# Stacking the first token tile alone, masks ahead of the turn, Silu for the result gate and a halved last result in an attention and expert kernel

## The chip, the cores and the metric

The kernel runs on one core of one Trainium2 chip. A core has five engines with a queue of instructions each: TensorE (PE, with its weight loads shown apart as PEld), VectorE (DVE), ScalarE (ACT), GpSimd (POOL) and SyncE (SP), which here issues all DMAs. Engines meet at semaphores only. The metric is the device time of one execution in microseconds; lower is better.

## The reference

The input is x of shape (2, 1024, 128) in fp32. With xn = layernorm(x), an attention block gives s and a block of experts gives y, and the result is x + s * silu(y):

```python
xn = _layernorm(x, axis=-1)
s = attention(xn)          # s = xn + global(rmsnorm(xn)); s = s + local(rmsnorm(s))
g = _silu(experts(xn))     # 8 experts, 4 chosen per token, gate and up of 256, down to 128
x = x + s * g
```

Both attentions have 16 query heads and 4 key heads of 8 numbers, with rotary positions and normalised queries and keys. The global one is causal over 1024 tokens, the local one looks back over 32.

## The kernel before

There are two batches of 1024 tokens, in eight tiles of 128 tokens each. A half batch is four tiles (HT = 4). Half batches are numbered qh: 0 and 1 are the first and second half of batch 0 in the global attention, 2 and 3 those of batch 1, and 4 to 7 the same halves in the local attention.

`schedule()` writes out one list of steps. Each engine's block walks through that list and issues its own part of every step, so an engine's queue has the order of the list, and so has SP's queue of DMAs. A step such as ("Q", 0, "split") is a piece of the chain that makes queries and keys of half batch 0: statistics, norm, transposition of x, two projections, rotation, then "split" and "copies" (VectorE) and "turn" (SP).

"split" writes each rotated number as an fp16 high part and an fp16 rest into the tile `stk` (L1154, L1155), for all four token tiles in one instruction each. "copies" repeats both parts into two further places (four instructions, L1159 and L1160) and raises `s_stk`. In "turn", SP waits for `s_stk` and issues four transposing DMAs (L479), one for each token tile t, from `stk` into `qkT`; each raises its own semaphore `s_turn[t]`.

The global attention runs over units (b, t, kt): queries of tile t against keys of tile kt, the diagonal kt = t first. For each unit TensorE makes scores (`scores`, L668), ScalarE exponentials of 2 x 1024 columns (L897), and two steps later TensorE multiplies by the values (L681). At the end of a token tile VectorE evacuates the sum (L1232). In a diagonal unit eight small products write the causal mask into the banks first (`hide`, L653). Before them TensorE waits for `s_turn[t]`. Units 0, 1, 3 and 6 are the diagonals of tiles 0 to 3; unit 10 is the diagonal of tile 4, the first of half batch 1.

Ahead of unit 0 stand eight filler products (`keep_busy`, L586, KEPT_BUSY = 8), whose result nothing reads. They write into the bank that unit 0 takes over.

The tile `vb` of the local attention must be zero before values are put into it. Two DMAs of 1 MB each do that from the zeroed `kz`; SP issues them in step G of unit CLEARED = 2 (L459), behind the turn of half batch 0.

After the attention comes the stage of the experts: gate and up products (L800), Silu on ScalarE (L925), two VectorE steps (L1271, L1274) and the down product (L828), which sums over all experts of 512 tokens in the bank Y. The local attention lies between these steps. After each of the four groups of 512 tokens `y_back` copies Y into `yT` (ScalarE, L931), TensorE turns it into the bank LO (L836), ScalarE takes tanh of the half of it (L939), and VectorE multiplies (tanh + 1) by LO (L1282), which is twice silu. `result` multiplies by one half and the attention (L1292), adds x (L1293), and SP stores 512 tokens (L513). For the last group all of this stands at the end with nothing beside it.

Of the kernel before, what the change touches and what calls it, by code (L numbers as in the profile page):

```python
# [18 lines left out]
B, S, D = 2, 1024, 128  # L19
# [32 lines left out]

KEPT_BUSY = 8
CLEARED, BANDED = 2, 9

# [165 lines left out]
def gated_attention_moe_kernel(nc, hidden, n1, n2, g_wq, g_kvd, g_ku, g_vu, g_wo, l_wq, l_wk, l_wv, l_wo,  # L221
# [8 lines left out]
    with ctx:  # L230
# [105 lines left out]
        def chain_bank(step):  # L336

            return SIDE if step < NU + 2 else TURN

        def q_banks(qh):  # L340

            if qh == 0:
                return [bank(0), bank(1), bank(2)]
            return [SIDE if qh < 6 else LO] * 3
# [66 lines left out]
        s_yt = sem("y_transposed")  # L411
        s_yth = sem("y_tanh")
        s_yd = sem("y_times_tanh")
        s_out = sem("result_ready")
# [6 lines left out]
        def _(sp):  # L421
# [47 lines left out]
            def qkv(qh, k):  # L469

                q, h = divmod(qh, 2)
                b, ph = STAGES[q]
                if k == "turn":
                    sp.wait_ge(s_stk, qh + 1)
                    if qh == 0:
                        sp.wait_ge(s_zero, 3)
                    for t in range(HT):
                        at = (h * HT + t) * 128
                        sp.dma_start(qkT[:, b, :, at:at + 128], stk[:, t * HEADS:(t + 1) * HEADS, :, :].rearrange("p a b d -> p (a b d)"),  # L479
                                     transpose=True).then_inc(s_turn[h * HT + t], 16)  # L480
# [29 lines left out]
            def result(g):  # L510
                b, c = divmod(g, NCH)
                sp.wait_ge(s_out, g + 1)
                sp.dma_start(out[b, c * CH:(c + 1) * CH, :].rearrange("(t p) d -> p t d", p=128),  # L513
                             YS[c].rearrange("p (t d) -> p t d", d=D)).then_inc(s_st, 16)

            steps = {"Q": qkv, "G": global_step, "R": router, "F": ffn, "O": result}
            for kind, *args in SCHEDULE:
                if kind in steps:
                    steps[kind](*args)
            sp.wait_ge(s_st, B * NCH * 16)  # L520


        @block.tensor
        def _(pe):
# [111 lines left out]
            def scores(u):  # L636

                b, t, kt = UNITS[u]
                if kt == t:
                    pe.wait_ge(s_turn[t], 16 * (b + 1))  # L640
                if u == 0:
# [20 lines left out]
                if kt == t:  # L662
                    for part in range(2):
                        pe.wait_ge(s_half, 2 * (b * T + t) + part + 1)
                        hide(2 * part + 1, 0)
                        hide(2 * part, 1)
                for c in range(KVH):
                    last = nc.tensor.matmul(banks[c], kT[32 * c:32 * c + 32, b, kt * 128:(kt + 1) * 128],  # L668
                                            qT[32 * c:32 * c + 32, b, :, t * 128:(t + 1) * 128], start=kt != t, stop=True, skip_group_check=True)
                    if c % 2 == 1:  # L670
                        last.then_inc(s_sc, 1)
# [158 lines left out]
            def y_back(g, k):  # L830
                if k == 1:
                    pe.wait_ge(s_ys, g + 1)
                    value_bank_evacuated()
                    results_out[0] = g + 1
                    for i in range(CH // 128):
                        last = nc.tensor.transpose(LO[:, i * 128:(i + 1) * 128], yT[:, i * 128:(i + 1) * 128], ident)  # L836
                    last.then_inc(s_yt, 1)

# [8 lines left out]
        def _(act):  # L847
# [80 lines left out]
            def y_back(g, k):  # L928
                if k == 0:
                    act.wait_ge(s_dn, (g + 1) * E * IT)  # L930
                    nc.scalar.activation(yT[:, :], Y, ACT.Copy).then_inc(s_ys, 1)  # L931
                else:
                    c = g % NCH
                    act.wait_ge(s_yt, g + 1)
                    if g == 0:
                        act.wait_ge(s_cw, B)
                    if c == 0 and g > 0:
                        act.wait_ge(s_st, g * 16)
                    nc.scalar.activation(YS[c], LO, ACT.Tanh,  # L939
                                         scale=0.5).then_inc(s_yth, 1)  # L940

# [67 lines left out]
        def _(dve):  # L1009
# [34 lines left out]
            def weights(n):  # L1044
                if n == NW:
# [7 lines left out]
                        .then_inc(s_pe_, 1)  # L1053

            def qkv(qh, k):
                q, h = divmod(qh, 2)
# [92 lines left out]
                if k == "split":  # L1149

                    if qh > 0:
                        for t in range(HT):
                            dve.wait_ge(s_turn[(qh - 1) % 2 * HT + t], 16 * ((qh - 1) // 2 + 1))
                    link(nc.vector.tensor_copy(stk[:, :, 0, :], rot[:, :, :]))  # L1154
                    link(nc.vector.tensor_tensor(stk[:, :, 3, :], rot[:, :, :], stk[:, :, 0, :], ALU.subtract))  # L1155
                if k == "copies":
                    st = stk[:, :, :, :].rearrange("p (t h) w d -> p t h w d", t=HT)
                    for w in range(2):
                        nc.vector.tensor_copy(st[:, :, 0:H, 1 + w, :], st[:, :, 0:H, 3 * w, :])  # L1159
                        last = nc.vector.tensor_copy(st[:, :, H:HEADS, 1 + w, :], st[:, :, H:HEADS, 3 - 3 * w, :])  # L1160
                    last.then_inc(s_stk, 1)
                if ph == "g":
# [112 lines left out]

            def y_back(g, k):

                if k == 1:
                    c = g % NCH
                    dve.wait_ge(s_yth, g + 1)  # L1280
                    y = YS[c]
                    nc.vector.scalar_tensor_tensor(y, y, 1.0, LO, ALU.add, ALU.mult).then_inc(s_yd, 1)  # L1282

            def result(g):

                b, c = divmod(g, NCH)
                ts = slice(c * CH // 128, (c + 1) * CH // 128)
                part = lambda a: a.rearrange("p t d -> p (t d)")
                y = YS[c]
                dve.wait_ge(s_x1, B * T + (b * T + (c + 1) * CH // 128) // 2)  # L1290
                dve.wait_ge(s_yd, g + 1)
                link(nc.vector.scalar_tensor_tensor(y, y, 0.5, part(x[:, b, ts, :]), ALU.mult, ALU.mult))  # L1292
                nc.vector.tensor_tensor(y, y, part(xs[:, b, ts, :]), ALU.add).then_inc(s_out, 1)  # L1293

            def first_weights():
# [7 lines left out]

            steps = {"P": first_weights, "Q": qkv, "R": router, "G": global_step, "PV": values_step, "L": local_step, "F": ffn, "Y": y_back,
                     "W": weights, "O": result}
# [42 lines left out]
```

## Time and profile before

| | |
|---|---|
| time, median of 3 runs | 389.66 us (388.83 to 391.18) |
| time of the profiled execution | 389.51 us |
| its span, first to last instruction | 387.8 us |
| busy share PE, DVE, ACT | 90%, 77%, 63% |

The span is that of the instructions; 1.7 us of the profiled execution's time lie around it. In the rows below times are us from the start of the span unless marked ns; L12 is line 12 of the kernel. A busy TensorE is not a TensorE at its peak, since matmuls overlap.

### The profile page before, as it was taken

How to read it: one execution, taken by the hardware profiler on the slowest of the kernel's cores; microseconds unless marked ns; L12 is line 12 of the kernel's file. 1: busy time of each engine (PE TensorE's matmuls, PEld its weight loads, DVE VectorE, ACT ScalarE, POOL GpSimd, SP SyncE). 2: the span in 40 equal slices, each digit the busy share in tenths (PEclk: the TensorE clock that was granted, in tenths of full speed). 3: DMA queues.
4: the chain of work that ended last, by engine and by line, in shares of the span. 5: the costliest groups of instructions: out<-in, count | busy, mean ns of one | idle time of the engine just before them, and what ended most of it. 6: DMA issues, size and time to landing. Idle time of an engine off the chain costs nothing.

```text
span 387.8 us, 6170 instructions
## 1 busy us (share of the span) xinstructions
PE 349.7 (90%) x2185; PEld 158.0 (41%) x2185; DVE 300.0 (77%) x721; ACT 243.1 (63%) x304; POOL 10.4 (3%) x26
## 2 busy tenths in 40 slices
PE   1888799999999998998999799997999999999993
PEld 1653123323223323323554445644444554545451
DVE  5886956885864775786999997799996996859783
ACT  1679878999998999894364263633636354463631
POOL 7300000000000000000000000000000000000000
PEclk9999989999999999999999999999999999999997
DMA  5965210021003027104203152030133410300000
GB/s 155 311 93 220 36 35 3 0 36 34 2 3 69 0 93 197 15 3 81 15 6 108 32 97 63 3 100 11 34 52 79 140 63 3 108 2 27 1 2 27
DMA packets 54414, 22.84 MB, mean 59 GB/s; under 512 B 40112, under 2 KB 50016, under 8 KB 54128
## 3 DMA queue, kind: packets, MB, share of 16 engines
q1 hardware_dynamic: 54384, 22.44, 24.1%
q8 instruction: 18, 0.29, 0.3%
q14 instruction: 12, 0.10, 0.1%
HBM read 13.16 MB, written 1.11 MB: 37 GB/s over the span
## 4 chain that ended last, share of the span: by engine, by line
PE 68%; DVE 14%; ACT 12%; issue 4%; DMA 2%; DVEq 0%; ACTq 0%
PE ps L800 17%; PE ps L681 13%; PE ps L828 11%; PE ps L668 5%; ACT P L897 4%; PE ps L760 3%; PE ps L621 3%; PE ps L653 3%; ACT L925 2%; PE ps L693 2%; ACT P L925 2%; PE ps L710 1%; DVE P L1271 1%; ACT P L908 1%; DVE oT L1232 1%
## 5 line engine op out<-in xcount | busy, mean ns | idle before, releaser
L897 ACT ACTIVATE P<-ps 128x1024 f32<-128x1024 f32 x144 | 135.0, 1045 | 11.9 <-PE ps L668 11.3
L925 ACT ACTIVATE P<-ps,gub 128x512 f32<-128x512 f32 x64 | 43.2, 687 | 65.4 <-PE ps L800 64.2
L681 PE MATMUL ps<-P,v 128*32 128x512 f32 x576 | 77.6, 611 | 1.1 <-DVE oT L1232 1.1
L828 PE MATMUL ps<-P,dnT 128*128 128x512 f32 x128 | 65.7, 596 | 0.1
L1262 DVE TENSOR_SCALAR P<-ps,gub 128x512 f32<-128x512 f32 x64 | 47.7, 745 | 11.2 <-PE ps L800 11.2
L800 PE MATMUL ps<-xh,guh 128*128 128x512 f16 x128 | 48.7, 380 | 4.4 <-ACT P L925 4.4
L800 PE MATMUL ps<-xl,guh 128*128 128x512 f16 x128 | 48.5, 379 | 0.0
L800 PE MATMUL ps<-xh,gul 128*128 128x512 f16 x128 | 48.5, 379 | 0.0
L1271 DVE SCALAR_TENSOR_TENSOR P<-P,wb 128x512 f32<-128x512 f32 x64 | 43.7, 683 | 4.5 <-ACT P L925 4.2
L1274 DVE SCALAR_TENSOR_TENSOR P<-P 128x512 f32<-128x512 f32 x64 | 44.3, 692 | 2.2
L668 PE MATMUL ps<-qkT 32*128 32x512 f16 x288 | 28.9, 389 | 4.1 <-ACT P L897 3.7
L828 PEld LDWEIGHTS ps<-P,dnT 128*128 128x128 f32 x128 | 23.8, 190 | 12.7 <-issue 2.8
L668 PEld LDWEIGHTS ps<-qkT 32*128 32x128 f16 x288 | 7.9, 91 | 51.1 <-ACT P L897 48.2
L800 PEld LDWEIGHTS ps<-xh,guh 128*128 128x128 f16 x128 | 12.5, 98 | 22.2 <-issue 10.1
L915 ACT ACTIVATE oT<-ps 128x512 f32<-128x512 f32 x8 | 4.8, 598 | 24.3 <-PE ps L765 24.3
L908 ACT ACTIVATE P<-ps 128x512 f32<-128x512 f32 x32 | 17.4, 594 | 3.5 <-PE ps L743 3.4
L800 PEld LDWEIGHTS ps<-xl,guh 128*128 128x128 f16 x128 | 12.5, 98 | 15.2 <-issue 10.9
L800 PEld LDWEIGHTS ps<-xh,gul 128*128 128x128 f16 x128 | 12.5, 98 | 15.1
L681 PEld LDWEIGHTS ps<-P,v 128*32 128x32 f32 x576 | 11.4, 108 | 13.9 <-issue 4.9
L1232 DVE COPY oT<-ps 128x512 f32<-128x512 f32 x16 | 11.1, 691 | 6.0 <-PE ps L681 5.9
L653 PE MATMUL ps<-yT 64*128 64x256 f16 x128 | 12.6, 279 | 2.7 <-DMA qkT<-stk 2.0
L925 ACT ACT_TABLE_LOAD x9 | 11.5, 1283 | 5.3 <-PE ps L681 5.1
(157 smaller groups left out, 429.8 us busy)
## 6 DMA issues: line engine op xcount, KB each, us to landing
wb<-combine_rows SPq DMA_DIRECT2D x8, 1024.0 KB, 5.8
P<-_L_ffn_gate_up_proj_dram SPq DMA_DIRECT2D x4, 512.0 KB, 6.7
vb<-kz SPq DMA_DIRECT2D x2, 1024.0 KB, 6.3
xs<-in_L_attn_hidden_dram SPq DMA_DIRECT2D x4, 256.0 KB, 3.9
P<-in_L_ffn_down_proj_dram SPq DMA_DIRECT2D x1, 1024.0 KB
qkT<-stk SPq DMA_TRANSPOSE x32, 2.5
kz<-qkT SPq DMA_DIRECT2D x16, 32.0 KB, 2.0
vb<-v SPq DMA_DIRECT2D x32, 9.0 KB, 1.9
```

What stands on the lines that cost most here:

```text
L653: return nc.tensor.matmul(banks[c].rearrange("p (j q) -> p j q", j=J)[:, :, rows], hides[rows, :], queries, start=g == c % 2, stop=False, ...
L668: last = nc.tensor.matmul(banks[c], kT[32 * c:32 * c + 32, b, kt * 128:(kt + 1) * 128], qT[32 * c:32 * c + 32, b, :, t * 128:(t + 1) * 128 ...
L681: last = nc.tensor.matmul(OB[32 * c:32 * c + 32, :], v[:, b, kt, c, :], P[:, u % 4, c * 512:(c + 1) * 512], start=first, stop=u in ENDS)
L800: last = nc.tensor.matmul(RING[m % 3], w[:, 4 * e + quarter, :], src[:, b, x0:x0 + CH], start=(w, src) == (guh, xh), stop=w is gul)
L828: nc.tensor.matmul(Y, dnT[:, r, :], up[:, m % 4, :], start=False, stop=r == E * IT - 1).then_inc(s_dn, 1)
L897: nc.scalar.activation(P[:, u % 4, part * 1024:(part + 1) * 1024], PAIR[(2 * u + part) % 3], ACT.Exp, scale=EXP_SCALE).then_inc(s_ex, 1)
L908: nc.scalar.activation(local_p(lt)[:, 2 * half:2 * half + 2, :, :].rearrange("p a j q -> p (a j q)"), LS[n % 2], ACT.Exp, scale=EXP_SCALE) ...
L925: nc.scalar.activation(act_in[:, n % 4, :], RING[(2 * n) % 3], ACT.Silu, scale=ALPHA / ACC, bias=gub[:, e, i:i + 1]).then_inc(s_gs, 1)
L1232: nc.vector.tensor_copy(oT[:, p % 3, :], OB).then_inc(s_o, 1)
L1262: nc.vector.tensor_scalar(up[:, n % 4, :], RING[(2 * n + 1) % 3], gub[:, e, IT + i:IT + i + 1], ACC * (1.0 + LIMIT), ALU.add, ALU.min).the ...
L1271: nc.vector.scalar_tensor_tensor(a, a, SILU_MAX, wb[:, r // IT, :], ALU.min, ALU.mult).then_inc(s_gw_, 1)
L1274: nc.vector.scalar_tensor_tensor(up[:, m % 4, :], up[:, m % 4, :], ACC * (1.0 - LIMIT), a, ALU.max, ALU.mult).then_inc(s_a, 1)
```

## The change

- The first token tile of half batches 0 and 1 is split, copied and signalled alone in the step "split"; the other three follow in the step "copies". SP waits for `s_stk` ahead of the first transposition and again ahead of the others. The other half batches are stacked as before.
- In a diagonal unit the wait for `s_turn[t]` moves from ahead of the masks to behind them, ahead of the score products.
- KEPT_BUSY goes from 8 to 4, CLEARED from 2 to 10.
- The gate of the result is one Silu on ScalarE in place of a tanh and a VectorE step. `result` multiplies with a plain product. `s_yth` is gone, and `s_yd` is raised by ScalarE.
- The last group is copied, turned, gated, multiplied, added and stored in two halves of 256 columns, the second by way of the bank TURN.

```diff
-KEPT_BUSY = 8
-CLEARED, BANDED = 2, 9
+KEPT_BUSY = 4
+CLEARED, BANDED = 10, 9
...
+        def result_bank(g, i):
+            return (LO, TURN)[i] if g == B * NCH - 1 else LO
+        def result_parts(g):
+            n = 2 if g == B * NCH - 1 else 1
+            return [(i, slice(i * CH // n, (i + 1) * CH // n)) for i in range(n)]
...
                 if k == "turn":
-                    sp.wait_ge(s_stk, qh + 1)
                     if qh == 0:
                         sp.wait_ge(s_zero, 3)
                     for t in range(HT):
+                        sp.wait_ge(s_stk, 2 * qh + (1 if t == 0 else 2))
...
             def scores(u):
-                if kt == t:
-                    pe.wait_ge(s_turn[t], 16 * (b + 1))
...
                         hide(2 * part + 1, 0)
                         hide(2 * part, 1)
+                if kt == t:
+                    pe.wait_ge(s_turn[t], 16 * (b + 1))
                 for c in range(KVH):
...
-                    nc.scalar.activation(yT[:, :], Y, ACT.Copy).then_inc(s_ys, 1)
+                    for i, at in result_parts(g):
+                        nc.scalar.activation(yT[:, at], Y[:, at], ACT.Copy).then_inc(s_ys, 1)
...
-                    nc.scalar.activation(YS[c], LO, ACT.Tanh,
-                                         scale=0.5).then_inc(s_yth, 1)
+                    for i, at in result_parts(g):
+                        act.wait_ge(s_yt, g + i + 1)
+                        nc.scalar.activation(YS[c][:, at], result_bank(g, i)[:, at], ACT.Silu).then_inc(s_yd, 1)
...
+            def split(t0, t1):
+                at = slice(t0 * HEADS, t1 * HEADS)
+                link(nc.vector.tensor_copy(stk[:, at, 0, :], rot[:, at, :]))
+                link(nc.vector.tensor_tensor(stk[:, at, 3, :], rot[:, at, :], stk[:, at, 0, :], ALU.subtract))
+            def copies(t0, t1):
+                st = stk[:, :, :, :].rearrange("p (t h) w d -> p t h w d", t=HT)[:, t0:t1]
+                for w in range(2):
+                    nc.vector.tensor_copy(st[:, :, 0:H, 1 + w, :], st[:, :, 0:H, 3 * w, :])
+                    last = nc.vector.tensor_copy(st[:, :, H:HEADS, 1 + w, :], st[:, :, H:HEADS, 3 - 3 * w, :])
+                return last
...
-                    link(nc.vector.tensor_copy(stk[:, :, 0, :], rot[:, :, :]))
-                    link(nc.vector.tensor_tensor(stk[:, :, 3, :], rot[:, :, :], stk[:, :, 0, :], ALU.subtract))
+                    if qh < 2:
+                        split(0, 1)
+                        copies(0, 1).then_inc(s_stk, 1)
+                    else:
+                        split(0, HT)
                 if k == "copies":
...
+                    if qh < 2:
+                        split(1, HT)
+                        copies(1, HT).then_inc(s_stk, 1)
+                    else:
+                        copies(0, HT).then_inc(s_stk, 2)
...
-            def y_back(g, k):
-                if k == 1:
-                    c = g % NCH
-                    dve.wait_ge(s_yth, g + 1)
-                    y = YS[c]
-                    nc.vector.scalar_tensor_tensor(y, y, 1.0, LO, ALU.add, ALU.mult).then_inc(s_yd, 1)
...
-                link(nc.vector.scalar_tensor_tensor(y, y, 0.5, part(x[:, b, ts, :]), ALU.mult, ALU.mult))
-                nc.vector.tensor_tensor(y, y, part(xs[:, b, ts, :]), ALU.add).then_inc(s_out, 1)
+                for i, at in result_parts(g):
+                    ts = slice((c * CH + at.start) // 128, (c * CH + at.stop) // 128)
+                    y = YS[c][:, at]
+                    dve.wait_ge(s_yd, g + i + 1)
+                    link(nc.vector.tensor_tensor(y, y, x[:, b, ts, :].rearrange("p t d -> p (t d)"), ALU.mult))
+                    nc.vector.tensor_tensor(y, y, xs[:, b, ts, :].rearrange("p t d -> p (t d)"), ALU.add).then_inc(s_out, 1)
```

## Rows read from the trace of the kernel before

**Rows 1.** Page, part 4: the chain that ended last, shares by engine.
```profile
PE 68%; DVE 14%; ACT 12%; issue 4%; DMA 2%; DVEq 0%; ACTq 0%
```

**Rows 2.** Stretches: us, busy us (instructions) by engine, granted TensorE clock, DMA.
```profile
core 0: us, PE busy (x) PEld busy (x) DVE busy (x) ACT busy (x) POOL busy (x), PEclk, DMA share, GB/s
30.00:32.00 2.00, 1.40 (x11) 0.89 (x10) 0.70 (x3) 2.00 (x4) 0.00 (x0) 1.00 0.56 148
...
27.60:48.00 20.40, 16.20 (x137) 5.28 (x133) 15.73 (x47) 19.16 (x21) 0.00 (x0) 1.00 0.56 127
48.00:52.40 4.40, 3.85 (x25) 0.75 (x25) 1.55 (x10) 1.94 (x2) 0.00 (x0) 0.61 0.38 84
```

**Rows 3.** Chain that ended last, in order of time: start, us, what.
```profile
24.91 1.73 PE ps L586 x8
26.64 0.67 PE ps L653 x8
...
27.69 1.92 ACT P L897 x2
...
44.38 4.13 DMA qkT<-stk
```

**Rows 4.** Timeline, half batch 0: start, us, instruction, count, idle time before.
```profile
20.99 0.49 DVE L1154 CAST stk<-rot 128x640 f16<-128x640 f32 x1
...
21.51 0.83 DVE L1155 TENSOR_TENSOR stk<-rot,stk 128x640 f16<-128x640 f32 x1
...
22.37 0.29 DVE L1159 COPY stk<-stk 128x512 f16<-128x512 f16 x1
22.58 0.19 DVE L1160 COPY stk<-stk 128x128 f16<-128x128 f16 x1
...
23.10 5.26 SPq L479 DMA_TRANSPOSE qkT<-stk  x4
...
28.26 0.69 DVE L1096 COPY xT<-ps 128x512 f32<-128x512 f32 x1 [1.33 <-PE ps L604]
```

**Rows 5.** Timeline around unit 10.
```profile
35.74 11.35 ACT L897 ACTIVATE P<-ps 128x1024 f32<-128x1024 f32 x12
...
44.76 0.68 DVE L1232 COPY oT<-ps 128x512 f32<-128x512 f32 x1
...
45.49 1.07 PE L681 MATMUL ps<-P,v 128*32 128x512 f32 x8 [0.20 <-DVE oT L1232]
...
48.55 0.95 PE L653 MATMUL ps<-yT 64*128 64x256 f16 x8 [1.99 <-DMA qkT<-stk]
...
50.09 1.94 ACT L897 ACTIVATE P<-ps 128x1024 f32<-128x1024 f32 x2 [3.00 <-PE ps L668]
...
52.50 5.65 ACT L897 ACTIVATE P<-ps 128x1024 f32<-128x1024 f32 x6 [0.47 <-PE ps L668]
...
52.99 0.29 DVE L1221 TENSOR_TENSOR x<-ps,x 128x128 f32<-128x128 f32 x1 [3.13 <-PE ps L710]
```

**Rows 6.** Tile qkT, 20 to 60 us: from issue to landing of eight transpositions.
```profile
DMA to landing us min/median/max: 2.5/2.5/4.5
```

**Rows 7.** Timeline, the last result.
```profile
377.92 0.42 DVE L1252 TENSOR_TENSOR x<-ps,x 128x256 f32<-128x256 f32 x1 [0.19 <-PE ps L787]
...
380.88 0.60 ACT L931 ACTIVATE yT<-ps 128x512 f32<-128x512 f32 x1 [4.23 <-PE ps L828]
...
381.54 0.66 PE L836 MATMUL ps<-k,yT 128*128 128x128 f32 x4 [0.69 <-ACT yT L931]
382.23 0.60 ACT L939 ACTIVATE pair_eq<-ps 128x512 f32<-128x512 f32 x1 [0.75 <-PE ps L836]
382.86 0.69 DVE L1282 SCALAR_TENSOR_TENSOR pair_eq<-pair_eq,ps 128x512 f32<-128x512 f32 x1 [3.19 <-ACT pair_eq L939]
...
385.09 0.37 SPq L513 DMA_DIRECT2D out_dram<-pair_eq  x1
```

**Rows 8.** Page, part 6, and its DMA view: issues, KB each, median us to landing.
```profile
kz<-qkT SPq DMA_DIRECT2D x16, 32.0 KB, 2.0
...
out_dram<-pair_eq SPq DMA_DIRECT2D x2, 256.0 KB, 2.3
```

**Rows 9.** Timeline, the second of the three middle results.
```profile
294.06 0.69 DVE L1282 SCALAR_TENSOR_TENSOR pair_eq<-pair_eq,ps 128x512 f32<-128x512 f32 x1 [2.06 <-ACT pair_eq L939]
```

More of the change, by code:

```diff
@@ L411, in gated_attention_moe_kernel @@
         s_yt = sem("y_transposed")
-        s_yth = sem("y_tanh")
-        s_yd = sem("y_times_tanh")
+        s_yd = sem("y_gated")
         s_out = sem("result_ready")
@@ L511, in result @@
                 b, c = divmod(g, NCH)
-                sp.wait_ge(s_out, g + 1)
-                sp.dma_start(out[b, c * CH:(c + 1) * CH, :].rearrange("(t p) d -> p t d", p=128),
-                             YS[c].rearrange("p (t d) -> p t d", d=D)).then_inc(s_st, 16)
+                for i, at in result_parts(g):
+                    sp.wait_ge(s_out, g + i + 1)
+                    sp.dma_start(out[b, c * CH + at.start:c * CH + at.stop, :].rearrange("(t p) d -> p t d", p=128),
+                                 YS[c][:, at].rearrange("p (t d) -> p t d", d=D)).then_inc(s_st, 16)
             steps = {"Q": qkv, "G": global_step, "R": router, "F": ffn, "O": result}
@@ L519, in _ @@
                     steps[kind](*args)
-            sp.wait_ge(s_st, B * NCH * 16)
+            sp.wait_ge(s_st, (B * NCH + 1) * 16)
         @block.tensor
@@ L831, in y_back @@
                 if k == 1:
[L832 to L837, printed above, removed]
+                    for i, at in result_parts(g):
+                        pe.wait_ge(s_ys, g + i + 1)
+                        if i == 0:
+                            value_bank_evacuated()
+                            results_out[0] = g + 1
+                        else:
+                            pe.wait_ge(s_x1, B * T + NPAIRS)
+                        for x0 in range(at.start, at.stop, 128):
+                            last = nc.tensor.transpose(result_bank(g, i)[:, x0:x0 + 128], yT[:, x0:x0 + 128], ident)
+                        last.then_inc(s_yt, 1)
             steps = {"P": first_weights, "Q": qkv, "R": router, "G": global_step, "PV": values_step, "S": local_scores, "L": local_step, "F": ffn, "Y": y_back,
@@ L930, in y_back @@
                     act.wait_ge(s_dn, (g + 1) * E * IT)
-                    nc.scalar.activation(yT[:, :], Y, ACT.Copy).then_inc(s_ys, 1)
+                    for i, at in result_parts(g):
+                        nc.scalar.activation(yT[:, at], Y[:, at], ACT.Copy).then_inc(s_ys, 1)
                 else:
                     c = g % NCH
-                    act.wait_ge(s_yt, g + 1)
                     if g == 0:
@@ L938, in y_back @@
                         act.wait_ge(s_st, g * 16)
-                    nc.scalar.activation(YS[c], LO, ACT.Tanh,
-                                         scale=0.5).then_inc(s_yth, 1)
+                    for i, at in result_parts(g):
+                        act.wait_ge(s_yt, g + i + 1)
+                        nc.scalar.activation(YS[c][:, at], result_bank(g, i)[:, at], ACT.Silu).then_inc(s_yd, 1)
             steps = {"Q": qkv, "R": router, "G": global_step, "E": local_job, "L": local_step, "F": ffn, "Y": y_back, "W": weights, "V": low_weights}
@@ L1153, in qkv @@
                             dve.wait_ge(s_turn[(qh - 1) % 2 * HT + t], 16 * ((qh - 1) // 2 + 1))
-                    link(nc.vector.tensor_copy(stk[:, :, 0, :], rot[:, :, :]))
-                    link(nc.vector.tensor_tensor(stk[:, :, 3, :], rot[:, :, :], stk[:, :, 0, :], ALU.subtract))
-                if k == "copies":
[L1157 to L1161, printed above, removed]
+                    if qh < 2:
[3 more added lines that the diff above has]
+                        split(0, HT)
+                if k == "copies":
+                    if qh < 2:
+                        split(1, HT)
+                        copies(1, HT).then_inc(s_stk, 1)
+                    else:
+                        copies(0, HT).then_inc(s_stk, 2)
                 if ph == "g":
@@ L1274, in ffn @@
                     nc.vector.scalar_tensor_tensor(up[:, m % 4, :], up[:, m % 4, :], ACC * (1.0 - LIMIT), a, ALU.max, ALU.mult).then_inc(s_a, 1)
-            def y_back(g, k):
-                if k == 1:
-                    c = g % NCH
-                    dve.wait_ge(s_yth, g + 1)
-                    y = YS[c]
-                    nc.vector.scalar_tensor_tensor(y, y, 1.0, LO, ALU.add, ALU.mult).then_inc(s_yd, 1)
             def result(g):
                 b, c = divmod(g, NCH)
-                ts = slice(c * CH // 128, (c + 1) * CH // 128)
-                part = lambda a: a.rearrange("p t d -> p (t d)")
-                y = YS[c]
                 dve.wait_ge(s_x1, B * T + (b * T + (c + 1) * CH // 128) // 2)
-                dve.wait_ge(s_yd, g + 1)
-                link(nc.vector.scalar_tensor_tensor(y, y, 0.5, part(x[:, b, ts, :]), ALU.mult, ALU.mult))
-                nc.vector.tensor_tensor(y, y, part(xs[:, b, ts, :]), ALU.add).then_inc(s_out, 1)
+                for i, at in result_parts(g):
+                    ts = slice((c * CH + at.start) // 128, (c * CH + at.stop) // 128)
[3 more added lines that the diff above has]
+                    nc.vector.tensor_tensor(y, y, xs[:, b, ts, :].rearrange("p t d -> p (t d)"), ALU.add).then_inc(s_out, 1)
             def first_weights():
@@ L1302, in first_weights @@
                 nc.vector.tensor_scalar(wproj["g"][:, H * HD:PROJ], SIDE[:, 128:192], norm_w["g"][:, 0:1], None, ALU.mult).then_inc(s_pe_, 1)
-            steps = {"P": first_weights, "Q": qkv, "R": router, "G": global_step, "PV": values_step, "L": local_step, "F": ffn, "Y": y_back,
+            steps = {"P": first_weights, "Q": qkv, "R": router, "G": global_step, "PV": values_step, "L": local_step, "F": ffn,
                      "W": weights, "O": result}
```

## The prediction

> **What bounds the kernel now.** I read the chain that ended last first: by engine it is mostly TensorE [rows 1], but it is an average over a start, an attention stage of 72 score units, a gate and down stage and a last result, so I went to the stretches. From 27.6 to 48.0 us ScalarE is busy 19.16 of 20.40 us and TensorE 16.20 [rows 2]: the exponentials follow each other without a gap, twelve of them in one block up to 47.09 [rows 5]. In the next stretch ScalarE works 1.94 of 4.40 us, and TensorE's granted clock is 0.61 of full, so for part of it it is on the lower of its two levels (1.2 GHz) [rows 2]. The chain in order of time names the two places: before the first exponential stand the eight filler products and the first masks, and at 44.38 the chain is one transposing DMA of 4.13 us [rows 3]. Behind it ScalarE waits 3.00 us for the scores of unit 10, the first that needs tile t=4, and another 0.47 us before the next unit [rows 5]. The third place is the end, where after the last down product five engine steps of a full 512 columns run one after the other, and then a store [rows 7].
>
> **The fillers (K, 8 to 4).** The eight take 1.73 us of the chain, 0.216 each; four less give **0.86 us** at the first exponential, if what stands behind them is ready then. They now end at 26.64 [rows 3], then at 25.78. Behind them wait the masks of unit 0, which need no stack any more, and the logits of VectorE (the add behind the copies, later by the lag worked out below). The tile t=0 was issued at 23.10 and a transposition lands in 2.5 us [rows 4, 6], so at 25.6: it was not the bound before and is not after. For half batch 0 the smaller stack only gives margin.
>
> **The stack in two (half batches 0 and 1).** Before: cast 0.49, subtraction 0.83, copies at 0.21 and 0.11 us from one to the next, the whole from 20.99 to 23.08, so 2.09 us [rows 4]. For one tile of four the columns are 160 instead of 640. The subtraction lies between the 128x128 one of 0.29 and the 128x256 one of 0.42 us [rows 5, 7]: 0.32. The cast lies between the 128-column copy of 0.19 and the 640-column cast of 0.49 [rows 4]: 0.24. The four copies of 128 and 32 columns are at or under the row of 0.19, overlapped as now: 0.45 in all. With two links of 0.03 the first tile is stacked after some 1.06 us, **1.03 us earlier**. The rest (480 columns: cast 0.40, subtraction 0.66, copies 0.63, links) takes 1.75, so VectorE is through after 2.81 us, **0.72 us later** than now (bounds 0.4 and 1.2, from the six added instructions at 0.07 to 0.19 each). In half batch 0 this lag is covered by the 1.33 us for which VectorE waits ahead of its xT copy [rows 4]. The later tiles issue at 23.8, 25.1 and 26.4, earlier than now, since each transposition holds the queue for 1.3 us (5.26 for four, [rows 4]).
>
> The Trainium skill's page "VectorE: DVE Perf Modes" (section "The TRN2 errata — SBUF-src ops pay a fixed extra latency per instruction") speaks against cutting the step: each added instruction pays its fixed term again, some 150 cycles by that page. At its 0.96 GHz that would be an estimate of 0.94 us of lag in place of 0.72, and the sum below would be 0.2 us smaller.
>
> **Unit 10, masks ahead of the turn.** All before it runs 0.86 earlier. The issue at 44.38 [rows 3] comes 1.03 + 0.86 earlier, at 42.5; with the median landing of 2.5 us [rows 6] tile 4 is there at 45.0, with the 4.13 of the chain at 46.6. On TensorE the values of unit 6 are queued ahead of the masks; they began at 45.49, when VectorE's evacuation of 44.76 was done, and took 1.07 [rows 5]. That evacuation stands behind the copies: 0.72 later and 0.86 earlier, so the values run from 45.35 to 46.4. Then the masks, 0.67 us at full clock [rows 3] (0.95 at the lower one, [rows 5]), which now run while the tile is on its way: 47.1. Scores and first exponential follow 0.35 us later (48.55 + 0.95 to 50.09 is 0.59 at the lower clock, [rows 5]; half of it and a semaphore): 47.45, against 50.09. That is 2.65 us earlier, of which 0.86 are the fillers': **1.79 us** new. What is late next is TensorE's own queue, by 0.5 to 2 us after the landing; ScalarE has ended unit 9 at 46.2 and still waits 1.2. The range of this term is 0 (a landing as late after the split as before) to 2.5 (the values not held up).
>
> **The clock behind it.** TensorE waited 1.99 us for the tile before 48.55 [rows 5], and the clock fell. With the gap closed I expect it to stay up, and the 0.47 us wait before 52.50 [rows 5] goes: **0.47** (bounds 0 and 0.9). VectorE idles 3.13 us before the residual at 52.99 [rows 5], just the room that the 3.1 us shift needs.
>
> **Clears at step 10.** Two issues on SP's queue, in front of no transposition but those of half batch 2, far later, and behind the four of half batch 1. SP then starts them near 48 instead of 28.41. Cost taken as nothing: their readers are in the local stage. If they run into the landing of tiles 5 to 7, the worst landing of this stretch is 4.5 instead of 2.5 us [rows 6], and the first of them is needed five units of some 1.9 us after unit 10.
>
> **Silu, and the last result in halves.** The tanh of the result runs 0.75 us after the copy with only TensorE's turn between [rows 7], so it shares the table that Silu has loaded, and Silu needs no load. In the three middle results 0.69 us leave VectorE. One of them stands on a short piece of the chain after 2.06 us of waiting for ScalarE [rows 9]; elsewhere TensorE is the bound: I take **0.2** (0 to 1.5). At the end, halves of 256 columns: ScalarE 0.40 (0.60 for 512 columns, 0.97 for 1024, [rows 5, 7]), VectorE 0.42 [rows 7]. Copy from 380.88 to 381.28, two transposes 0.45 (four take 0.66), Silu done at 382.17; from there VectorE is the bound with four operations of 0.42 and their links, to 383.9. The second store issues at 383.92 in place of 385.09 [rows 7]: **1.17 us**. A landing takes 2.3 us for 256 KB and 2.0 for 32 KB [rows 8], so the half store adds 0 to 0.3 more; I take 0, being nearer to the first.
>
> The Trainium skill's page "DMA: Bandwidth & Descriptors" (section "Anatomy of one DMA — SWDGE (gpsimd) path", the fit of a fixed 2.0 us and the bytes at 436 GB/s) puts the gain of the half landing at an estimate of 0.3 us, for 128 KB less; by it the term would be 1.47.
>
> **Sum.** 0.86 + 1.79 + 0.47 + 0.2 + 1.17 = 4.49 us off the profiled execution of 389.51: 385.0. The median of the runs shown stands 0.15 above that execution, so 385.1.
>
> **Rivals.** (1) Unit 10 doesn't gain: VectorE's lag, or a transposition that lands late again, keeps the exponential where it is relative to the start. The 4.13 us against the median of 2.5 [rows 3, 6] speak for it, TensorE's queue being the later one against. Then only 0.86, 1.17 and 0.2 are left: 387.3. (2) The early shift is given back in the attention stage, because VectorE, which did not stall, is the bound once its 3.13 us are used up. Only the end and the 0.2 remain: 388.1. (3) The other side: with four fillers less, TensorE goes into the gappy stretch behind the first exponential and its clock falls there. Its 16.20 us of work in 27.6 to 48.0 [rows 2] would be up to twice as long, some 12 us more than the 20.4 hold, and the time up to 397. It decides from about 8 us at the lower level, where it eats the 4.5. Against it: the clock is 1.00 in 30 to 32 us with TensorE busy 1.40 of 2 [rows 2], after the fillers, and from 24.91 to 27.31 the chain lies on TensorE without a break [rows 3].
>
> The Trainium skill's page "TensorE: Matmul & The Clock Gate" (Part 1) has the clock follow how busy TensorE has been; by it fewer fillers are a risk, and the shorter gap at unit 10 a gain.
>
> **Chances.** The forecast 0.70; rival 1 0.13; rival 2 0.10; rival 3 0.05; more than the sum 0.02. A measurement here tells about 0.5% (1.9 us, so 387.7) from no change. The forecast, the surplus and two thirds of rival 1 count as faster: 0.81; the rest of rival 1, and rival 2: 0.14; slower 0.05. The forecast's own range, all terms at their inner and outer bounds but not all at once, is 383.3 to 386.5; with rival 1 the range is 383.3 to 387.6.
>
> **What would show it.** Right: first exponential near 26.8; transposition of tile 4 issued near 42.5; less than 1.5 us of ScalarE's wait before unit 10; clock 1.00 through 48 to 52; the last store issued 3.0 us after the last down product in place of 4.2; no more table loads than now. Wrong: masks of unit 10 still behind 47.5, a clock under 1.00 before 45, or the distance from unit 11 to the end longer by more than 1 us.

## The result and the profile after

The changed kernel took 385.24 us (median of 20 runs, 385.01 to 387.11), the kernel before 388.69 us beside it (20 runs, 386.65 to 391.36). The ratio is 0.9923 with a 95% interval of 0.9902 to 0.9944, so the change is 0.8% faster, 2.2 to 3.8 us. The forecast of 385.1 us is 0.14 off. The forecast step, 4.5 us from 389.66, is larger than the medians' 3.45, since the 20 runs put the kernel before lower than the three that I had.

Both kernels' runs fall into groups. The lowest of the kernel before holds 6 of 20 runs (386.65 to 386.85), that of the changed kernel 13 of 20 (385.01 to 385.36). From lowest run to lowest run the change is worth 1.64 us, less than half of the difference of the medians.

The profiled execution of the changed kernel spans 383.26 us, that of before 387.79. These marks show where the 4.53 us between the two went (starts in us, from the two traces; the last column is the shift so far):

| mark | before | changed | shift |
|---|---|---|---|
| first exponential | 27.67 | 26.78 | -0.89 |
| exponentials of unit 3 (the seventh) | 33.92 | 33.20 | -0.72 |
| issue of tile 4's transposition | 44.38 | 42.66 | -1.72 |
| landing of tile 4 | 48.51 | 45.03 | -3.48 |
| first exponential of unit 10 | 50.09 | 47.59 | -2.50 |
| unit 11 | 52.50 | 49.41 | -3.09 |
| unit 15 | 62.13 | 58.91 | -3.22 |
| unit 42 | 115.24 | 112.24 | -3.00 |
| first Silu of the experts | 182.94 | 179.95 | -2.99 |
| end of the last down product | 380.85 | 377.91 | -2.94 |
| issue of the last store | 385.09 | 381.05 | -4.04 |
| end | 387.79 | 383.26 | -4.53 |

The timeline of the start, in the changed kernel: the small stack is done at 22.05, the rest at 23.76, and the four transpositions begin at 22.14 (in [rows 4] at 23.10).

```profile
20.95 0.24 DVE L1072 CAST stk<-rot 128x160 f16<-128x160 f32 x1
...
21.23 0.33 DVE L1073 TENSOR_TENSOR stk<-rot,stk 128x160 f16<-128x160 f32 x1
...
21.88 0.17 DVE L1080 COPY stk<-stk 128x32 f16<-128x32 f16 x1
...
22.14 5.50 SPq L487 DMA_TRANSPOSE qkT<-stk  x4
...
23.58 0.18 DVE L1080 COPY stk<-stk 128x96 f16<-128x96 f16 x1
...
26.78 1.94 ACT L910 ACTIVATE P<-ps 128x1024 f32<-128x1024 f32 x2 [1.14 <-PE ps L677]
```

The timeline around unit 10, which answers to [rows 5]. The values of unit 6 (L690) still begin at 45.48, held by VectorE's evacuation (L1263), which now stands behind the longer stack. (The row of the products names ScalarE, as an exponential ended just then, but the exponentials of unit 6 were long done. The row above it, the weight load of the same products, has the wait for the evacuation.) The masks (L660) follow at 46.48 with no wait for the tile, then the scores (L677). ScalarE waits 1.21 us where it waited 3.00, and then eight exponentials follow without the gap of 0.47.

```profile
42.66 6.35 SPq L487 DMA_TRANSPOSE qkT<-stk  x4
...
44.75 0.68 DVE L1263 COPY oT<-ps 128x512 f32<-128x512 f32 x1
...
45.48 0.16 PEld L690 LDWEIGHTS ps<-P,v 128*32 128x32 f32 x8 [0.40 <-DVE oT L1263]
45.48 1.07 PE L690 MATMUL ps<-P,v 128*32 128x512 f32 x8 [0.21 <-ACT P L910]
...
46.48 0.74 PE L660 MATMUL ps<-yT 64*128 64x256 f16 x8
...
47.16 0.39 PE L677 MATMUL ps<-qkT 32*128 32x512 f16 x4
...
47.59 7.44 ACT L910 ACTIVATE P<-ps 128x1024 f32<-128x1024 f32 x8 [1.21 <-PE ps L677]
```

The stretches of the same place (columns as in [rows 2]): the granted clock stays at 1.00 where it was 0.61 between 48.0 and 52.4. In 30 to 32 us, well behind the four fillers, it is 1.00 as before. The clears now fill the DMA engines from 50 us on (348 GB/s), and ScalarE goes on without a gap.

```profile
30.00:32.00 2.00, 1.49 (x10) 0.86 (x10) 0.86 (x5) 2.00 (x3) 0.00 (x0) 1.00 0.00 0
...
48.00:50.00 2.00, 1.79 (x22) 0.58 (x14) 1.66 (x11) 2.00 (x3) 0.00 (x0) 1.00 0.43 95
50.00:52.00 2.00, 1.98 (x24) 0.70 (x16) 1.56 (x7) 2.00 (x3) 0.00 (x0) 1.00 0.90 348
```

The timeline of the last result, against [rows 7]. Each engine takes the half as soon as the one before it hands it on, and VectorE's four operations of 0.42 follow each other. The two stores begin at 380.25 and 381.05, and the second lands in 1.80 us. Activation tables are loaded 18 times in both kernels, so Silu added no load.

```profile
377.94 0.66 ACT L945 ACTIVATE yT<-ps 128x256 f32<-128x256 f32 x2 [4.23 <-PE ps L837]
378.38 0.48 PEld L849 LDWEIGHTS ps<-k,yT 128*128 128x128 f32 x4 [1.30 <-ACT yT L945]
...
378.86 0.66 ACT L954 ACTIVATE pair_eq<-ps 128x256 f32<-128x256 f32 x2 [0.25 <-PE ps L849]
379.34 0.43 DVE L1315 TENSOR_TENSOR pair_eq<-pair_eq,x 128x256 f32<-128x256 f32 x1 [2.61 <-ACT pair_eq L954]
...
380.25 1.17 SPq L522 DMA_DIRECT2D out_dram<-pair_eq  x2
380.60 0.42 DVE L1316 TENSOR_TENSOR pair_eq<-pair_eq,xs 128x256 f32<-128x256 f32 x1
```

### The profile page after: what moved, and what is told of

Read it like the earlier page. It is cut to its first block, busy times and chain, and to the rows that moved or that the text cites. A ratio compares the mean times of both kernels' runs of the same rounds, so it can differ in the third digit from the quotient of the medians.

```text
span 383.3 us, 6160 instructions
## 1 busy us (share of the span) xinstructions
PE 347.8 (91%) x2181; PEld 157.7 (41%) x2181; DVE 299.3 (78%) x731; ACT 243.1 (63%) x306; POOL 10.3 (3%) x26
## 3 DMA queue, kind: packets, MB, share of 16 engines
HBM read 13.16 MB, written 1.11 MB: 37 GB/s over the span
## 4 chain that ended last, share of the span: by engine, by line
PE 68%; DVE 14%; ACT 12%; issue 5%; DMA 1%; DVEq 0%; ACTq 0%
PE ps L809 18%; PE ps L690 13%; PE ps L837 11%; ACT P L910 6%; PE ps L677 5%; PE ps L769 3%; PE ps L630 3%; PE ps L660 2%; ACT L938 2%; PE ps L702 2%; ACT P L938 2%; PE ps L719 1%; PE ps L752 1%; PE ps L750 1%; ACT P L921 1%
## 5 line engine op out<-in xcount | busy, mean ns | idle before, releaser
L690 PE MATMUL ps<-P,v 128*32 128x512 f32 x576 | 76.7, 605 | 1.1 <-DVE oT L1263 0.9
L1305 DVE SCALAR_TENSOR_TENSOR P<-P 128x512 f32<-128x512 f32 x64 | 44.3, 692 | 2.2
L677 PE MATMUL ps<-qkT 32*128 32x512 f16 x288 | 28.5, 383 | 4.3 <-ACT P L910 3.9
L677 PEld LDWEIGHTS ps<-qkT 32*128 32x128 f16 x288 | 8.0, 90 | 50.3 <-ACT P L910 47.4
L690 PEld LDWEIGHTS ps<-P,v 128*32 128x32 f32 x576 | 11.3, 108 | 13.8 <-issue 4.4
L1263 DVE COPY oT<-ps 128x512 f32<-128x512 f32 x16 | 11.0, 690 | 6.3 <-PE ps L690 6.3
L750 PE MATMUL ps<-outside,far 128*128 128x256 f16 x64 | 14.8, 273 | 0.0
```

The costliest lines, as they stand in the source:

```text
L690: last = nc.tensor.matmul(OB[32 * c:32 * c + 32, :], v[:, b, kt, c, :], P[:, u % 4, c * 512:(c + 1) * 512], start=first, stop=u in ENDS)
L750: nc.tensor.matmul(s[:, i * J * QW:(i + 1) * J * QW], far[:, :], band, start=True, stop=False)
L1305: nc.vector.scalar_tensor_tensor(up[:, m % 4, :], up[:, m % 4, :], ACC * (1.0 - LIMIT), a, ALU.max, ALU.mult).then_inc(s_a, 1)
```

## The experiments

The sum came out, but a sum can come out with wrong parts. Three questions were open. Which of the parts gains at unit 10: the earlier tile, the masks ahead, or the fillers? Was it really TensorE's queue that set unit 10 in the changed kernel, as the prediction has it? And why do the runs of both kernels lie up to 2 and more us apart?

**The kernel before once more.** No edit.

> The kernel before, unchanged, for a second profile. Theory: its runs lie apart by up to 3 us (386.65, 388.7, 389.5) because the transposition of tile 4 lands late in some executions and not in others. A run near 386.7 then shows a landing of 2.5 us (at 46.9), unit 10's first exponential near 48.0 in place of 50.09 and no fall of the clock; a run near 389.5 shows 4.1 us and the fall. Rival: the landing is late in each, and the spread is made elsewhere: then a run of any time shows 4.1 us and unit 10 near 50.1.

Its runs went from 386.62 to 392.31 us (ratio to the same kernel's runs beside it 0.9996, 0.9963 to 1.003); the profiled execution took 388.28. The transposition of tile 4 landed 3.79 us after its issue, and unit 10 began at 49.53. The landing was late again, but the clock did not fall. Its timeline around unit 10:

```profile
48.43 0.74 PE L653 MATMUL ps<-yT 64*128 64x256 f16 x8 [1.65 <-DMA qkT<-stk]
...
49.53 4.69 ACT L897 ACTIVATE P<-ps 128x1024 f32<-128x1024 f32 x5 [2.21 <-PE ps L668]
```

The stretch of [rows 2], in this execution:

```profile
48.00:52.40 4.40, 3.76 (x34) 1.15 (x34) 2.52 (x15) 2.87 (x4) 0.00 (x0) 1.00 0.47 105
```

So TensorE's wait for the tile of 1.65 us left the clock at 1.00, and one of 1.99 us was followed by a mean of 0.61 [rows 2, 5]. The length of the wait alone does not decide it: the two groups of runs, below, have a wait of 1.98 us with and without a fall. Against the first profile of before, unit 11 begins 1.14 us earlier and the end comes 1.22 earlier. A run near 386.7 with a prompt landing was not caught in a profile, so that half of the theory is not shown.

**Why the landing is late.** The DMA view, cut to the time between issue and landing of tile 4 (packets by queue), separates the profiles. In the kernel before, 44.3 to 48.6:

```profile
q1 hardware_dynamic: 1331, 0.33, 59.9%
q8 instruction: 1, 0.02, 1.8%
```

In the changed kernel, 42.6 to 45.1:

```profile
q1 hardware_dynamic: 672, 0.16, 29.1%
```

In the changed kernel no packet of the instruction queue lies between, and the tile landed in 2.37 us; with eight fillers it is the same (2.38). In the second profile of before (3.79), with masks behind (4.43), with the stack whole (3.65) and with the rest later (3.90) one such packet lies between. So all five late landings looked at in this way have the packet and both prompt ones have none. The three other profiles agree: two more late landings (3.89 and 4.00) with it, one prompt (2.38) without it. In the three prompt ones the packet runs only 3.6 us after the issue of tile 4, while tile 5 is on its way, and tile 5 lands 3.90 to 4.00 us after its issue.

What the packet does can be read from tile 3 of the changed kernel (issued at 26.36, landed at 30.91). All but two of its small packets are through by 28.45. From 28.50 to 29.80 the DMA view has the one packet of the instruction queue (16 KB, 0.96 us) and nothing else; the last two of the transposition follow at its end, and the landing 1.0 us behind them. In the run with masks behind, where the transposition of tile 3 was through by 28.48, the packet began at 28.77 and tile 3 landed in 2.48 us. So in these traces the end of a transposition stands behind that packet, where the packet comes before it is through. No run moved that packet alone, so an experiment on the cause is missing.

**Masks behind the wait.** The changed kernel with the old order.

```diff
                 b, t, kt = UNITS[u]
+                if kt == t:
+                    pe.wait_ge(s_turn[t], 16 * (b + 1))
...
-                if kt == t:
-                    pe.wait_ge(s_turn[t], 16 * (b + 1))
                 for c in range(KVH):
```

> The changed kernel with the wait for the turn put back ahead of the masks. My reading: in the changed kernel tile 4 landed at 45.03 and the masks began at 46.48, when the values of unit 6 were out of TensorE's queue, so the order of wait and masks is worth 0.0: unit 10's exponential stays at 47.6 and the time within 0.3 us of the changed kernel. Rival, as the prediction reads (masks run while the tile is on its way): the masks' 0.7 us come back, unit 10 at 48.3. If the landing is late by chance (4.1 us, at 46.8), the order is worth up to 0.4.

In its profiled execution (387.38 us) the tile landed late, at 47.14, and scores and exponential of unit 10 came 0.70 us later than in the changed kernel (timeline):

```profile
47.86 0.39 PE L677 MATMUL ps<-qkT 32*128 32x512 f16 x4
...
48.29 1.94 ACT L910 ACTIVATE P<-ps 128x1024 f32<-128x1024 f32 x2 [1.87 <-PE ps L677]
```

So the order is worth 0.70 us when the landing is late. I had allowed only 0.4 for that. Its lowest runs (385.03, 385.25) are those of the changed kernel (385.01 to 385.36), as they should be if a prompt landing makes the order worth nothing; none of them was profiled. The median is 386.71, with ratio 0.9931 (0.9905 to 0.9957), which the grouping of the runs, below, keeps from saying more.

**Stack whole.** The changed kernel with every half batch stacked in one piece, masks ahead and four fillers kept.

```diff
-                    if qh < 2:
+                    if qh < 0:
                         split(0, 1)
                         copies(0, 1).then_inc(s_stk, 1)
...
-                    if qh < 2:
+                    if qh < 0:
                         split(1, HT)
                         copies(1, HT).then_inc(s_stk, 1)
```

> The changed kernel with the stack of all half batches whole again; four fillers, masks ahead. Theory 1 (TensorE's queue behind VectorE's added 0.72 us sets unit 10): issue of tile 4 near 43.5, values of unit 6 from 44.6 to 45.7, masks to 46.4; with a landing of 2.5 us the tile is there at 46.0 and unit 10's exponential starts near 46.8, some 0.8 earlier than with the stack in two, and the time is 0.8 lower. With a landing of 4.1 us (47.6) unit 10 starts near 48.0 to 48.1 and the time is 0.5 higher. Rival 2 (the earlier tile is what gained the 1.8 us): unit 10 at 49.2 and the time 1.6 higher.

The time is 385.38 us (384.90 to 388.53), ratio 0.9918 (0.9892 to 0.9944): not to be told from that with the stack in two. The queue did what theory 1 says. Values of unit 6 began at 44.60, 0.88 earlier, and the masks ended by 46.3. But the tile landed late, at 47.14, and that set the scores (timeline):

```profile
44.60 1.06 PE L690 MATMUL ps<-P,v 128*32 128x512 f32 x8 [0.21 <-DVE oT L1263]
45.60 0.74 PE L660 MATMUL ps<-yT 64*128 64x256 f16 x8
47.18 0.40 PE L677 MATMUL ps<-qkT 32*128 32x512 f16 x4 [0.84 <-DMA qkT<-stk]
...
47.61 2.86 ACT L910 ACTIVATE P<-ps 128x1024 f32<-128x1024 f32 x3 [1.41 <-PE ps L677]
```

With the stack in two the queue ends at 47.16, with the stack whole the tile lands at 47.14. The two bounds lie on each other, and unit 10 begins at 47.6 either way. Rival 2, 49.2, is out: unit 10 gains the 1.8 us without the stack in two. The landing that set it was itself a late one; with a prompt one the whole stack should do better still, which no profile shows.

**Eight fillers.** The changed kernel with KEPT_BUSY = 8.

> The changed kernel with eight fillers again. Theory: the first exponential comes 0.86 us later (27.65), and what of it is left at unit 10 is 0.7, since 0.17 of the 0.89 were already given back at exponential 6: time 0.7 higher. Rival: VectorE's chain of half batch 1 sets unit 10 whatever the start does, and the time is the same within 0.2.

The first exponential came at 27.69 and unit 10 at 48.31, 0.91 and 0.72 later, with the tile prompt and the same 1.21 us of ScalarE's waiting. The span is 384.0, 0.75 us more, and the lowest runs lie at 385.8 (ratio 0.9939, 0.9907 to 0.9971). The theory holds: four fillers cost 0.9 at the place and 0.7 at the end. The timeline:

```profile
24.76 1.89 PE L595 MATMUL ps<-guh,far 128*128 128x512 f16 x8
...
27.69 1.94 ACT L910 ACTIVATE P<-ps 128x1024 f32<-128x1024 f32 x2 [2.00 <-PE ps L677]
30.03 17.08 ACT L910 ACTIVATE P<-ps 128x1024 f32<-128x1024 f32 x18
48.31 1.94 ACT L910 ACTIVATE P<-ps 128x1024 f32<-128x1024 f32 x2 [1.21 <-PE ps L677]
```

**Last result whole, Silu kept.**

```diff
-            n = 2 if g == B * NCH - 1 else 1
+            n = 1
...
-            sp.wait_ge(s_st, (B * NCH + 1) * 16)
+            sp.wait_ge(s_st, B * NCH * 16)
```

> The changed kernel with the last result in one piece again, Silu kept. By the prediction the 1.17 us of the end divide into the VectorE step that Silu replaces (0.69 and its 0.10 of waiting) and 0.4 from the halves; the landing, 1.80 us for the half store against 2.29 for the whole, belongs to the halves too. Theory: from the end of the last down product to the store's issue 3.4 us (4.24 before, 3.14 changed), landing 2.3, time 0.8 higher than the changed kernel. Rival: Silu itself brings nothing, since ScalarE's table or the wider Silu eats it: issue 4.2 us after the down product, time 1.6 higher.

From the end of the last down product the store issues after 3.53 us (before 4.24, changed 3.14), the landing takes 2.28 (2.28, 1.80), and the end comes after 6.23 (6.94, 5.35). So Silu is worth 0.71 at the end and the halves 0.88: 0.38 in the issue and 0.48 in the landing. The profiled span is 384.37, 1.11 more than the changed kernel's, of which 0.23 stand at the first exponential already and 0.88 are the end's. The theory holds at the end (0.8 expected). The runs say less: the median is 387.91 us (386.20 to 388.42; ratio 0.9961, 0.9931 to 0.9991), with six of ten in an upper group, and the lower four (386.20 to 386.41) lie 1.2 above those of the changed kernel. The timeline of its last result:

```profile
379.52 0.60 ACT L954 ACTIVATE pair_eq<-ps 128x512 f32<-128x512 f32 x1 [0.75 <-PE ps L849]
380.22 0.69 DVE L1315 TENSOR_TENSOR pair_eq<-pair_eq,x 128x512 f32<-128x512 f32 x1 [3.26 <-ACT pair_eq L954]
380.94 0.69 DVE L1316 TENSOR_TENSOR pair_eq<-pair_eq,xs 128x512 f32<-128x512 f32 x1
381.66 0.37 SPq L522 DMA_DIRECT2D out_dram<-pair_eq  x1
```

**The rest of the stack later.** The step "copies" of half batch 1 moves behind step 7, in which VectorE normalises and evacuates.

```diff
-Q(1, "newton2", "rotate"), Q(1, "split", "turn"), Q(1, "low", "low")]
+Q(1, "newton2", "rotate"), Q(1, "split", "split"), Q(1, "copies", "turn") + Q(1, "low", "low")]
```

> The changed kernel with the rest of half batch 1's stack (three tiles) one step later, behind VectorE's normalisation and evacuation that TensorE's values of unit 6 wait for. Theory 1 (TensorE's queue, held by VectorE's rest of the stack, sets unit 10): values of unit 6 begin near 44.7 in place of 45.48, masks end near 46.4, unit 10's exponential at 46.8, 0.8 earlier, and the time 0.8 lower, if tile 4 lands in 2.5 us (45.1); with a landing of 4 us or more it starts at 47.3 to 47.6 and gains 0 to 0.3. Rival: ScalarE or the landing is the bound anyway: 47.6 and the same time.

The queue moved as theory 1 has it, by more than I gave it: values of unit 6 at 44.41 and masks at 45.41. But the tile landed late (3.90 us, at 47.11), so unit 10 began at 47.59, as expected for that case (timeline):

```profile
44.41 1.06 PE L690 MATMUL ps<-P,v 128*32 128x512 f32 x8
...
45.41 0.79 PE L660 MATMUL ps<-yT 64*128 64x256 f16 x8
...
47.16 0.39 PE L677 MATMUL ps<-qkT 32*128 32x512 f16 x4 [0.95 <-DMA qkT<-stk]
```

The time is 386.31 us (384.97 to 387.80; ratio 0.9941, 0.9909 to 0.9972), no gain over the changed kernel. In both runs that take the queue away, this one and the one with the stack whole, the late landing is what comes next; in neither was an execution with a prompt landing profiled, so the 46.8 that I expected of one is not shown.

**The same, half batch 0 whole.** The edit above, and the two conditions `qh < 2` read `qh == 1`.

> The same, and half batch 0 stacked whole as before the change. Theory: for half batch 0 the smaller stack brings only margin and costs VectorE 0.7 us: exponential 0 stays at 26.8, the 0.17 us given back by exponential 6 (its xh waits for VectorE) come back, so 0.2 us lower than the run with the rest later. Rival: tile 0's later landing (25.6 for 24.6) delays the first exponential: 0.2 to 0.5 higher.

The first exponential stayed at 26.80, with tile 0 issued at 23.16 for 22.14. The first exponential of unit 1 starts at 29.14, and at 29.12 in the run with the stack whole; with the small stack in half batch 0 it starts at 29.32 (changed kernel), 29.36 (masks behind) and 29.36 (rest later). The lower runs lie at 384.61 to 384.94 (median 385.62, ratio 0.9914, 0.9882 to 0.9946). For half batch 0 the smaller stack costs 0.2 us and brings nothing, as the theory has it.

**The same, without fillers.** KEPT_BUSY = 0 on top.

> The same without any filler product. Theory (each filler costs its 0.216 us): the masks of unit 0 start at 24.9, tile 0 has landed at 25.6, the first exponential starts near 26.0, 0.8 us earlier, and 0.6 to 0.8 of that last to unit 10 and the end. Rival 1 (VectorE's chain to half batch 1 is the bound from here): first exponential 0.8 earlier, exponential 6 the same, time the same. Rival 3 of the prediction (the fillers hold the clock): a clock under 1.00 between 25 and 40 us, and the time higher by 1 us or more.

The first exponential came at 26.29, 0.51 earlier and not 0.8. This execution is 0.20 later from the start (its stack begins at 21.18 for 20.98), and the scores of unit 0 now wait for tile 0, which landed at 25.82; that costs 0.16 (timeline):

```profile
25.86 0.10 PEld L677 LDWEIGHTS ps<-qkT 32*128 32x128 f16 x4 [0.28 <-DMA qkT<-stk]
25.86 0.39 PE L677 MATMUL ps<-qkT 32*128 32x512 f16 x4
26.29 1.94 ACT L910 ACTIVATE P<-ps 128x1024 f32<-128x1024 f32 x2 [0.44 <-PE ps L677]
```

The stretch behind it:

```profile
26.00:40.00 14.00, 11.60 (x101) 4.11 (x97) 10.36 (x31) 13.37 (x15) 0.00 (x0) 1.00 0.26 36
```

0.22 of it were left at unit 10 (the tile landed late again, at 46.67) and at the end: span 382.60 for 382.82. The clock is 1.00 from 26 to 40 us without any filler, so the prediction's third rival is out. The lower runs, 384.31 to 384.67, lie 0.7 us under those of the changed kernel; the median of 386.00 (ratio 0.9919, 0.9891 to 0.9946) does not, since five of its nine runs are in the upper group. It is no proven gain over the changed kernel.

**The two groups of runs.** The 20 runs of the changed kernel lie at 385.01 to 385.36 (13) and at 386.73 to 387.11 (7). Two experiments were profiled in the upper group, masks behind and rest later, and in both the clock is down between 218 and 224 us. Stretches of the changed kernel, then of the kernel with masks behind:

```profile
214.00:218.00 4.00, 2.02 (x10) 1.04 (x9) 3.90 (x11) 0.60 (x1) 0.00 (x0) 1.00 0.00 0
218.00:224.00 6.00, 6.00 (x34) 3.45 (x33) 5.56 (x10) 4.82 (x7) 0.00 (x0) 1.00 0.62 112
```

```profile
214.00:218.00 4.00, 2.08 (x8) 0.75 (x6) 3.90 (x11) 0.69 (x1) 0.00 (x0) 1.00 0.01 4
218.00:224.00 6.00, 5.94 (x24) 3.27 (x25) 4.92 (x9) 3.06 (x4) 0.00 (x0) 0.72 0.49 109
```

In both kernels TensorE has just waited 1.98 us for the evacuation of the first local pair, which stands behind the stack of half batch 6 on VectorE. All ten profiles, those of the kernel before too, have this wait (1.98 to 1.99 us). The clock falls behind it in these two and in none of the other eight. Where it fell, the lag behind the changed kernel grew from 0.70 us at the 14th Silu of the experts to 2.37 at the 16th. So in these two executions the upper group is one fall of the clock that costs 1.7 us, in a place that the change did not touch. No run of the changed kernel's own upper group was profiled, so for its seven runs this is argued. Their mean granted clocks fit: 0.996 or less in all seven, 0.999 or more in nine of the thirteen others. No result is on record for a shorter wait there.

## Why the prediction was right

**Fillers.** Right at the place (0.89 for 0.86) and 0.14 too much for what comes behind. By the seventh exponential 0.72 are left, and eight fillers cost 0.72 at unit 10 and 0.75 at the end. The part that went is VectorE's: its later stack delays the second half batch's xT (28.06 for 28.26, only 0.20 earlier), which ScalarE copies ahead of unit 1. The cover of 1.33 us that the prediction named was the wait before the fillers went; it should have been reckoned with the shift, 1.33 less 0.86.

**The stack in two.** Every term came out: 1.10 us for the small stack (1.06 forecast), and 0.72 of lag (the rest is done at 23.76, where the whole stack was done at 23.08, and the start was 0.04 earlier). The Trainium skill's page "VectorE: DVE Perf Modes" (section "The TRN2 errata — SBUF-src ops pay a fixed extra latency per instruction") gave an estimate of 0.94 us for the six instructions. The trace gave 0.72, and shows why it can be less: the small copies, 0.17 to 0.20 us long, overlap and start 0.07 to 0.11 apart. What the part is worth is another matter: nothing for half batch 0 (0.2 lost), and nothing for half batch 1 in the runs with the stack whole. The prediction had it as the reason for the earlier tile and then let TensorE's queue set the time. It did not put the question what the whole stack would give, where the same sum (44.6 for the values, masks to 46.3) leads to the landing.

**Unit 10 and the masks.** 1.78 us new for 1.79, at 47.59 for 47.45, and for the named reason: the masks began when the values of unit 6 were through, 1.45 us after the landing. What makes up the gain is now known better. With the stack whole, unit 10 begins at the same time with the tile at 47.14. There it is the masks that no longer stand between landing and scores (0.70 in the run with masks behind, 0.95 at the lower clock), and the landing, 0.65 us earlier than the fillers alone make it.

**The clock.** Right, 0.59 at unit 11 and 0.72 by unit 15 for 0.47. But it is a term of that one execution of the kernel before. In the second profile the tile was late as well, and the clock stayed. There the whole difference to the changed kernel is 3.31 us of span. This is the step that was mis-sized for the median: the sum took an execution with a late landing and a fallen clock, and 0.15 us between it and the median of three runs. The median of 20 lay 1 us lower. In the lowest group the step is 1.64 us, hardly more than the end alone gives (1.58). If the landing is prompt there, as the theory has it, unit 10 of the kernel before would start near 48.0, only 0.4 behind the changed kernel's. So much of the gain ahead of the end seems to be that unit 10 no longer depends on a late landing; no profile of that group shows it.

**Clears.** Nothing, as costed: they run from 49.06 on, and the shift grows from 3.09 to 3.22 under them. Tile 3 landed 4.51 us after its issue before and 4.55 after, with the clears behind it or not. No result is on record for taking them back alone.

**Silu and the halves.** The 0.2 of the middle results did not come: the shift goes from 2.99 to 2.94 over the whole stage of the experts. TensorE is the bound there, and a shorter queue on VectorE gains nothing there. The end gave 1.58 for 1.17. The issue was right (1.10), with 0.72 from Silu and 0.38 from the halves. The landing was the mis-sized term: 0.48 us where I took 0 and bounded it by 0.3. The Trainium skill's page "DMA: Bandwidth & Descriptors" (section "Anatomy of one DMA — SWDGE (gpsimd) path") had a gain there, of an estimated 0.3 us, and the trace sides with it against my value: 2.28 us for 256 KB, 1.80 for 128. Its absolute figures do not hold here: that section's fit is for DMAs that GpSimd issues, while SP issues these, and its fixed 2.0 us alone is more than the 1.80 measured for the whole landing. The row of 32 KB in 2.0 us that I took for a bound is of a transfer into the on-chip tile `kz`, while this one goes to `out_dram`, and it is no bound on it.

**Given back.** Some 0.2 us went in the attention stage between units 39 and 42, and stayed lost. The same step stands in every run that stacks half batch 1 in two within one step (unit 39 to 42 takes 5.97 or 5.98 us, before 5.77), and it is absent with the stack whole and with the rest later (5.77). What carries it there from tile 4 is open.

**The total.** Against the profile of before, the parts give 0.72 (fillers), 1.78 (unit 10), 0.72 (clock), 0.22 given back, 0.05 lost in the experts and 1.58 at the end. The mechanisms were the named ones, but that the total comes within 0.04 of 4.49 is in part luck: the end gave 0.41 more than its term, the fillers and the middle results some 0.4 less. It is luck too that the median falls on 385.1: the baseline was 1 us high, and 13 of the 20 runs lie in the lower group. Had the upper one held most of them, the median would have been near 386.9, outside the forecast's own range. (389.66 less 4.49 is 385.17, which the prediction gives as 385.1.)

## What to carry to other kernels

When a wait has two causes that end within a microsecond of each other, work out both, for the change and for each part of it alone: here the shorter queue of the whole stack gained nothing while the tile landed late, and the earlier tile of the stack in two nothing while the queue was long. Put work that needs no data ahead of the wait for data; it pays just when the data are late. And take more than one profile before costing a stall: one that comes from a late landing and a fallen clock belongs to the execution, not to the kernel.

## What was not expected of the hardware

One and the same wait of TensorE of 1.98 us was followed by a clock of 1.00 in eight executions and of 0.72 and 0.73 over the stretch of 6 us behind it in two. Tile 4's transposition took 2.4 us in three profiles and 3.6 to 4.4 in the other seven. Each late one had a packet of the instruction queue in its time, each prompt one had none, and in the clearest case only two small packets of the transposition were left, which ran when that packet of 16 KB had ended.
